# Waiting for every four gathers in three layers of a message-passing kernel

## What was changed

In layer 0, after every fourth gather GpSimd now waits until all four have landed. In layers 1 and 3 it does the same, and it tells by `arrived` at that point that the four are there, no longer during the next four. Layer 2 is as before.

```diff
@@ layer 0, in body
                         pool.indirect_dma_start(
                             gath[q][:, u, :], None, table_dram[n][:, :],
                             bass.IndirectOffsetOnAxis(ap=flat[:, u * w + first:u * w + first + 1].bitcast(I32), axis=0)).then_inc(S[f"ga{q}{u // HALF}"].sem, 16)
+                        if u % HALF == HALF - 1:
+                            wait(pool, S[f"ga{q}{u // HALF}"], half * (16 * HALF) + 16 * HALF)
+                            pool.sem_inc(s_apart["pool"], 1)
@@ layers 1 to 3, in columns
                         pool.indirect_dma_start(
                             gath_all[:, u, :], None, table_dram[n][:, :],
                             bass.IndirectOffsetOnAxis(ap=index_r[q][:, u:u + 1], axis=0)).then_inc(S[f"gc{h}"].sem, 16)
-                        if v == HALF - 2 and (h or not is_static(r) or r):
+                        if n != 2 and v == HALF - 1:
+                            wait(pool, S[f"gc{h}"], r * (16 * HALF) + 16 * HALF)
+                            pool.sem_inc(S["arrived"].sem, 1)
+                        if n == 2 and v == HALF - 2 and (h or not is_static(r) or r):
                             wait(pool, S[f"gc{(h - 1) % 4}"], (r + (1 if h else 0)) * (16 * HALF))
                             pool.sem_inc(S["arrived"].sem, 1)
                     if is_static(r) and r * RING_COLS + count == COLS:
                         h = (count - 1) // HALF
-                        if (count - 1) % HALF < HALF - 2:
+                        if n == 2 and (count - 1) % HALF < HALF - 2:
                             wait(pool, S[f"gc{(h - 1) % 4}"], (r + (1 if h else 0)) * (16 * HALF))
                             pool.sem_inc(S["arrived"].sem, 1)
                         wait(pool, S[f"gc{h}"], r * (16 * HALF) + 16 * ((count - 1) % HALF + 1))
```

## The computation

```python
h = jnp.maximum(_layernorm(x, axis=-1), 0.0)
...
l0, l1 = _fctp_scalar_attr(x0, x1, a, W_l1_0, W_l1_1)
y0 = l0[edge_src]
y1 = l1[edge_src]
e0 = edge_attr[:, :1]
e1 = edge_attr[:, 1:4]
m0 = w0 * y0 * e0
m1 = (w1 * y0)[:, :, None] * e1[:, None, :]
m2 = (w2 * e0)[:, :, None] * y1
m3 = w3 * jnp.einsum('eud,ed->eu', y1, e1) * INV_SQRT3
...
s0 = jax.ops.segment_sum(m0, edge_dst, num_segments=N) * inv
...
x = x + out
```

## Where the time went without the edit

| | |
|---|---|
| time, median of 3 runs | 8062.31 us (8038.93 to 8091.24) |
| span of the profiled execution | 8211.3 us |
| GpSimd busy in the span | 4006.1 us (49%) |
| VectorE, ScalarE busy | 3476.8, 3472.5 us (42% each) |
| TensorE matmul busy | 5036.2 us (61%) |
| edge phase of layer 0, about | 1700 to 3380 us |
| layer 1, about | 3520 to 5200 us |
| layer 2, about | 5220 to 6250 us |
| layer 3, about | 6250 to 7950 us |

### One profiled run, no edit

One profiled execution on the slowest core, in us unless ns is written; L12 is line 12 of the kernel. 1 busy time (PEld: TensorE's weight loads), 2 busy tenths in 40 slices (PEclk: granted clock), 3 DMA queues, 4 the chain that ended last, 5 costly groups with the idle time before them and its releaser, 6 DMA issues. The chain is left out here.

```text
span 8211.3 us, 118595 instructions
## 1 busy us (share of the span) xinstructions
PE 5036.2 (61%) x24426; PEld 4316.2 (53%) x24427; DVE 3476.8 (42%) x11481; ACT 3472.5 (42%) x14717; POOL 4006.1 (49%) x4467
## 2 busy tenths in 40 slices
PE   5254611057777777867777777644444666766777
PEld 3132301046666666756666666533333666666666
DVE  5253500035555555634444444422222544444455
ACT  0000000024444433445555555566666645555554
POOL 6535255545444545444444444566655444444444
PEclk7576755578888888978888888755555788888888
DMA  8212122223222223121111111122222121121211
GB/s 274 94 38 52 30 56 55 53 57 63 60 59 63 61 59 63 35 56 49 48 47 48 48 46 45 50 64 63 64 63 64 46 51 50 49 50 46 51 50 39
DMA packets 643944, 484.23 MB, mean 59 GB/s; under 512 B 437482, under 2 KB 551593, under 8 KB 643707
## 3 DMA queue, kind: packets, MB, share of 16 engines
q0 software_dynamic: 181776, 292.84, 14.1%
q1 hardware_dynamic: 379563, 149.21, 7.5%
q10 hardware_dynamic: 82496, 40.92, 1.7%
HBM read 400.40 MB, written 96.88 MB: 61 GB/s over the span
## 5 line engine op out<-in xcount | busy, mean ns | idle before, releaser
L899 POOL DMA_INDIRECT gath<-table,small x2346 | 2225.6, 949 | 2171.4 <-DVE work L1498 1248.8
L1070 ACT ACTIVATE sel<-acc,rows 128x32 f32<-128x32 f32 x10560 | 2347.7, 310 | 453.1 <-issue 430.2
L1481 DVE TENSOR_TENSOR acc<-acc,bank 128x160 f32 (+1 forms) x3520 | 1209.7, 344 | 2361.6 <-remote 792.3
L1903 PE MATMUL bank<-work,sel 128*128 128x160 f32 (+1 forms) x5280 | 1517.2, 373 | 643.9 <-DVE acc L1481 582.7
L1877 PE MATMUL bank<-w,work 128*128 128x224 f32 (+2 forms) x5280 | 1319.9, 378 | 677.9 <-ACT work L1053 261.6
L1877 PEld LDWEIGHTS bank<-w,work 128*128 128x128 f32 (+1 forms) x5280 | 1022.0, 216 | 812.4 <-issue 487.8
L1903 PEld LDWEIGHTS bank<-work,sel 128*128 128x128 f32 x5280 | 1041.5, 221 | 745.4 <-DVE acc L1481 653.8
L1905 PE MATMUL bank<-work,sel 128*128 128x160 f32 x5280 | 1304.6, 333 | 0.0
L875 POOL DMA_INDIRECT gath<-table,rows x880 | 832.5, 946 | 891.1 <-DVE work L1515 337.6
L752 POOL DMA_INDIRECT rows_a<-acc x782 | 750.3, 960 | 840.1 <-ACT acc L989 607.2
L1905 PEld LDWEIGHTS bank<-work,sel 128*128 128x128 f32 x5280 | 1058.6, 220 | 60.5
(11 more groups left out here) (296 smaller groups left out, 3706.8 us busy)
## 6 DMA issues: line engine op xcount, KB each, us to landing
rows<-rows_b SPq DMA_DIRECT2D x330, 128.0 KB
gath<-table,small POOLq DMA_INDIRECT x2346
rows_a<-acc ACTq DMA_DIRECT2D x1, 30360.0 KB, 102.8
rows<-rows_a SPq DMA_DIRECT2D x110, 256.0 KB
acc<-in_rows_a SPq DMA_DIRECT2D x34, 793.5 KB
gath<-table,rows POOLq DMA_INDIRECT x880
acc<-in_rows_b SPq DMA_DIRECT2D x34, 368.0 KB
rows_a<-acc POOLq DMA_INDIRECT x782
```

Source lines behind the costliest of these rows:

```text
L899: pool.indirect_dma_start(gath_all[:, u, :], None, table_dram[n][:, :], bass.IndirectOffsetOnAxis(ap=index_r[q][:, u:u + 1], axis=0)).then ...
L1070: i = act.activation(sel[q][:, t, at:at + BIN], hot, ACT.Copy, scale=e[:, k:k + 1])
L1481: dve.tensor_tensor(sums, sums, bank(6 + b, P, 256 * h, 256 * h + L.width), ALU.add).then_inc(S["fl"].sem, 1)
L1903: pe.matmul(out, sel[qv][:, t, 96:224], work[:, a + NF:a + NF + L.width], start=True, stop=False, skip_group_check=True)
```

## A guess before measuring

The prediction took no engine to be full where the change acts, with VectorE idle in remote stalls. It summed 8062 - 290 (stalls) + 100 (layer 0 waits) = 7872 us, range 7680 to 8120 us in 8 cases of 10.

## Timing with the edit

Faster: a run takes 2.6% less time than it did.

The changed kernel took 7852.18 us (median of four runs, 7847.32 to 7863.64) beside 8071.07 us for the kernel before (8038.93 to 8091.24). The ratio is 0.9744, with a 95% interval of 0.9722 to 0.9767: 219 us less.

What follows compares the result with a forecast made beforehand.

Steps and rivals of the forecast that it cites:

- two engines with different waits stop together: In the stretch read closely, VectorE and ScalarE both stop about 6 us and resume within 2 us of a gather run's end.
- stalls of the engines' own instruction supply: Layers 0, 1 and 3: VectorE's remote waits, about 1166 us, are instruction-supply stalls once per loop body, drawn out by unbroken gathers.
- a quarter of the 1166 us goes: Layers 0, 1 and 3: cutting gather runs to four removes 290 us of VectorE's remote waits.
- The price of the wait in layer 0: Layer 0: 1.9 us for each of 220 fours, 418 us against 337.6 us of GpSimd's waiting; 100 us charged.
- layers 1 and 3 have room for the wait: Layers 1 and 3: 1.9 us added to each of 196 + 196 fours fits in the time gathers waited for VectorE.
- hearing earlier of an arrival in layers 1 and 3 hardly counts: Layers 1 and 3: earlier telling of an arrival hardly counts, since their ring is mostly full; no size given.
- The strongest case for a slower kernel: Stalls independent of gathers; GpSimd at 6.8 us per four paces layer 0; about 8190 us; over 1% slower given 0.16.

Runs made afterwards that it cites:

- the change with bounds: The changed kernel with only assertions added on the loaded counts that VectorE, TensorE and GpSimd wait against; 7894.24 us, ratio 0.9809.

## Afterwards

### Why the prediction was right in direction and time, and where its steps missed

The main cause of the 219 us is that the change breaks up unbroken runs of gathers. With long runs the engines' signals, TensorE's to VectorE and ScalarE above all, are recorded several microseconds late, and the waiting engines stand idle. The number that shows it: with a pause of 2.1 to 2.5 us for other GpSimd work after every four gathers and no wait for a landing the kernel took 7663.99 us; with the same pause cut to 0.45 us it took 8124.41 us, and the kernel before took 8050 us beside them (both pause kernels carry some 42 us of bounds on loaded counts, the kernel before none). VectorE's idle times over 2 us of this kind in layers 0, 1 and 3 were 7 us in all in the first and 1021 us in the second; they were 1159 us before and 19 us after the change. What it is in a long run that holds the signals up stays open: the pause that helped also outlasted the four's last landing, recorded 1.6 us after its last gather ends, and the one that didn't help ended before it, so the cure may be the gap in the issuing or that nothing was left in flight.

The steps of the prediction, one by one:

- That two engines with different waits stop together and go on near the end of an unbroken run of gathers, and that breaking the runs takes these stalls away, was right. Of the runs of six gathers or more in layers 0, 1 and 3 of the kernel before, 199 of 202 contain a stall of over 2 us of VectorE or ScalarE, of the shorter ones 38 of 187.
- That they are stalls of the engines' own instruction supply, once per loop body, was wrong. They come with runs: with a landing wait after every eight gathers in layer 0, 108 of 110 runs of six to eight had a stall, while the loops there have about 54 rounds; with every four, none was left in layer 0 over the same loops. The Trainium skill says in "Runtime: NRT & Kernel Launch", section "Instruction fetch mechanics", that a taken branch to a page outside the window forces a DMA fetch and a stall. By that rule the stalls would have stayed at the loops' branches after the change, each with a fetch; this case's traces show neither. Of the kernel before the trace records 109 DMA packets of the kind "instruction", in queues 8 and 14, and none from 1760 to 3370 us, where VectorE's stalls add up to 467 us; the packets there are all of two other kinds:

```profile
DMA packets 258720, 98.56 MB, mean 61 GB/s; under 512 B 231840, under 2 KB 245280, under 8 KB 258720
...
q0 software_dynamic: 40320, 68.87, 17.2%
q1 hardware_dynamic: 218400, 29.69, 12.0%
```

- The term "a quarter of the 1166 us goes" was the wrong size. Practically all went (1159 us of stalls to 19 us). But the kernel doesn't get back what one engine's stalls add up to. In layer 0 nothing measurable was gained: the changed kernel with layer 0 as before took 7899.72 us and, with layer 0's waits, 7894.24 us (both carry 42 us of bounds). There the wait took back what the end of the stalls gave: VectorE's idle time over 2 us went from 669 to 766 us, now nearly all for landings.
- The price of the wait in layer 0 was sized from a landing of 1.9 us, 6.8 us for a four, and 100 us in all. The 1.9 us were misread: they run from a gather's end to a product of VectorE that by its row had waited for TensorE. Measured, the last landing comes 1.6 us after the fourth gather's end, but GpSimd needs another 1.0 us until the next gather starts, so it stands 2.6 us idle, 2.3 us more than between any two gathers; a four takes 1642.6 / 220 = 7.47 us, which is the pace of the whole layer: VectorE waits 710.9 us for landings there. A landing wait after eight gathers instead of four made layer 0 109 us shorter with most of its stalls still in it, and the pause without a wait made it 111 us shorter than the change with bounds. The Trainium skill, "DMA: Bandwidth & Descriptors", section "Anatomy of one DMA — SWDGE (gpsimd) path", gives about 2.0 us plus the bytes over 436e3 for a DMA from GpSimd; for 128 rows of 640 bytes that is an estimate of 2.2 us. The trace agrees roughly: the last landing of a four comes 2.6 us after its last gather starts, the 1.6 us above after it ends.
- That layers 1 and 3 have room for the wait was only partly right. GpSimd's waits for VectorE fell from 628.7 to 160.2 us in layer 1, but VectorE now waits 248.2 us there for arrivals. The gain of the kernel still comes from these two layers: with layer 0 put back as it was, the kernel kept all of it that the runs can tell. In the profiled executions these layers went from 1619 and 1574 us to 1466 and 1465 us, the one before being 140 us above its median.
- That hearing earlier of an arrival in layers 1 and 3 hardly counts was too low. With GpSimd's waits kept but the arrival told during the next four again, the kernel took 7925.75 us beside 7894.24 us (both with bounds), 32 us more.

So the 7872 us forecast lay 20 us from the 7852.18 us measured in part by luck, by terms that made up for each other: the sum had 25 us of net gain in layer 0, where there was about none, and 166 us in layers 1 and 3, where there were some 200.

The strongest case for a slower kernel said that the stalls don't depend on the gathers. They do. Its other half, that GpSimd becomes the pace of layer 0, came true, though not by the prediction's own figure: 220 fours of 6.8 us are 1496 us, less than the 1674 us that the layer took before. The 8190 us given for this case rest on no sum.

### What to carry to other kernels

When idle times of several engines end on nothing that the profile can name, lay them beside what GpSimd issues: here the length of an unbroken run of indirect DMAs decided them, not the mean traffic, which rose from 61, 48 and 50 to 63, 53 and 53 GB/s in layers 0, 1 and 3 as they went. Break such runs with a gap that is long enough, and don't buy the gap with a wait for the landing where the issuing engine is already near the pace: with a pause of about 2.1 us of other work in place of the wait the kernel took 7663.99 us, 188 us less than the changed one, though it carried 42 us of bounds on top. Size a change by what becomes the pace once the stalls are gone, not by the sum of the stalls.

### What the runs showed of the hardware that was not expected

**Late signals during long runs of gathers.** TensorE's timeline of the kernel before, at a place in layer 1 where VectorE stood idle for 5.6 us up to 4512.94 us and ScalarE for 6.2 us up to 4513.80 us, both put down to "remote":

```profile
4506.90 1.89 PE L1853 MATMUL bank<-attrT,w 128*100 128x256 f32 x8
4508.63 0.81 PE L1877 MATMUL bank<-w,work 100*128 100x192 f32 x4
...
4510.10 0.43 PE L1905 MATMUL bank<-work,sel 128*128 128x160 f32 x2
4515.02 0.68 PE L1877 MATMUL bank<-w,work 100*128 100x192 f32 x1 [4.48 <-ACT work L1053]
```

ScalarE's line 1053 waits for the eight matmuls of line 1853 alone. They end at 4508.79 us by the record, TensorE goes on with later work until 4510.53, and ScalarE starts at 4513.80. The trace also holds the updates of the semaphores: the one for these eight matmuls is recorded at 4513.77, and four for sums of products that end up to 4 us apart in the timeline (4506.52 to 4510.53) come between 4513.61 and 4513.95. Ends of matmuls are modelled in the profile, so for this one place it stays open whether the matmuls or only their signals were late. What it is in GpSimd's issuing, or in the gathers in flight, that holds signals up was not found. In layer 1 of the kernel before, the middle half of VectorE's and ScalarE's stalls in runs of six or more begin 4.0 to 6.8 us after the run's start, about when its fourth gather ends (4.7 us); the change's runs of four stop there.

It isn't TensorE alone. Counted over the trace's records of semaphore updates, stretches of over 2.5 us without an update from any engine were 123, 81 and 101 in layers 0, 1 and 3 of the kernel before, 13, 29 and 22 after the change, 33, 8 and 14 with the pause and 104, 52 and 84 with the short one. In the 123 of layer 0, instructions that send an update ended all the same: TensorE's in 100 of them, SyncE's in 68, VectorE's in 54, ScalarE's in 43, GpSimd's in 39. The records aren't complete, so only their fall says something.

**Layer 2, which kept its unbroken runs, kept its stalls**: 216 us of VectorE's and 263 us of TensorE's own before, 199 and 181 us after. Whether it would gain from a pause wasn't tried.

**TensorE's granted clock was higher after the change.** Its mean went from 0.86, 0.84 and 0.84 of full speed in layers 0, 1 and 3 to 0.96, 0.91 and 0.89. In layer 2, where TensorE's matmuls are busy less than half the time, it was 0.52 both times. Of its two levels, 1.2 and 2.4 GHz, TensorE had the upper one for most of layers 0, 1 and 3 and the lower one for nearly all of layer 2. What part of the gain this is wasn't separated.
